# A graph layer on one core: split x kept in DRAM between two stages, DMA transpose in the FFN, and one multiply moved from GpSimd to VectorE

## The diff under test

Stage A's split x goes to a new DRAM tensor from a ring of four buffers; stage B loads it back and has no normalising, turning or splitting of its own. That copy is normalised with the RMS factor as well, so the product with W_comb is multiplied by the factor's reciprocal (`rms`) where it is added up, and the query exponentials need no scale. The product with g_f has two pairs of PSUM banks in turn. The multiply by the reciprocal sums runs on VectorE. In stage C the rows are split first, and SyncE turns the bf16 halves by a DMA transpose.

```diff
 # SyncE, stage A
+                b = s - 4
+                if b.within(NB):
+                    wait(sp, xlo_ready, b.n + 1)
+                    sp.dma_start(split_block(b), xs_a[:, b.ring(4)].rearrange("p h k f -> p (h k f)")).then_inc(xs_stored[b.ring(4)], 16)
 # SyncE, stage B
+                    sp.dma_start(xs_b[:, ld.ring(4)].rearrange("p h k f -> p (h k f)"), split_block(ld)).then_inc(xsb_in[ld.ring(4)], 16)
 # SyncE, stage C
+            def turn_c(s):
+                if s.within(NC):
+                    k = s.ring(2)
+                    wait(sp, chi_ready, s.n + 1)
+                    wait(sp, clo_ready, s.n + 1)
+                    wait(sp, h_ps, (s - 1).of(FK, 1))
+                    sp.dma_start(xs_c[:, k], rows_s[:, k].rearrange("p h j c -> p (h j c)"), transpose=True).then_inc(xt_c[k], 16)
 # GpSimd, stage B
-                    wait(pool, xn_ready, s.n + 1)
+                    wait(pool, xb_in[k], s.of(16, 4) + 16)
-                    wait(pool, q_sums, 2 * t.n + 2)
-                    qv = q_e[0:n, k].rearrange("p (h d) -> p h d", d=DH)
-                    g.tensor_tensor(qv, qv, q_inv[0:n, k].unsqueeze(2).to_broadcast([n, 16, DH]), ALU.mult).then_inc(q_scaled, 1)
 # ScalarE, stage B
-                        ins = sc.copy(xs_b[:, s.ring(2), 0, k]..., psum[k]...)
-                        ins = sc.activation(xn[0:n, k, j], x_r[0:n, b.ring(4), j], ACT.Identity, scale=inv_sd[...], bias=shift[...])
-                    for j in range(J):
-                        ins = sc.activation(q_e[0:n, k, j * P:(j + 1) * P], ..., ACT.Exp, scale=inv_rms[...])
+                    sc.activation(q_e[0:n, k], q_e[0:n, k], ACT.Exp).then_inc(q_exp, 1)
 # ScalarE, stage C
-                    for k in range(2):
-                        ins = sc.copy(xs_c[:, b.ring(2), 0, k], psum[k][:])
+                    sc.copy(rows_s[:, b.ring(2), 0], ln_c[:, b.ring(2)]).then_inc(chi_ready, 1)
 # VectorE, stage A, once per two blocks
-                    v.tensor_copy(inv_sd[:, cols], pow_out[:, k, 0])
-                    v.tensor_copy(inv_rms[:, cols], pow_out[:, k, 1])
-                    v.tensor_copy(shift[:, cols], pr[:, 8]).then_inc(scale_step, 1)
+                    v.reciprocal(rms[:, cols], pow_out[:, k, 1])
 # VectorE, stage B
-                    for h in range(2):
-                        ins = v.tensor_tensor(s_b[...], psum[4 + h]..., x_r[0:n, b.ring(4), sv], ALU.add)
+                    for j in range(J):
+                        ins = v.scalar_tensor_tensor(s_b[0:n, b.ring(4), j], psum[4 + j // 2][...], rms[0:n, bass.ds(b.n * J + j, 1)],
+                                                     x_r[0:n, b.ring(4), j], ALU.mult, ALU.add)
-                    for k in range(2):
-                        ins = v.tensor_tensor(part(xs_b[:, s.ring(2), 1, k]), part(psum[k][:]), part(xs_b[:, s.ring(2), 0, k]), ALU.subtract)
+                    wait(dve, q_sums, 2 * b.n + 2)
+                    qv = q_e[0:n, k].rearrange("p (h d) -> p h d", d=DH)
+                    v.tensor_tensor(qv, qv, q_inv[0:n, k].unsqueeze(2).to_broadcast([n, 16, DH]), ALU.mult).then_inc(q_scaled, 1)
 # VectorE, stage C
-                        ins = v.tensor_tensor(xs_c[:, b.ring(2), 1, h], psum[h][:], xs_c[:, b.ring(2), 0, h], ALU.subtract)
+                    v.tensor_tensor(rows_s[:, b.ring(2), 1], ln_c[:, b.ring(2)], rows_s[:, b.ring(2), 0], ALU.subtract).then_inc(clo_ready, 1)
 # TensorE, stage B: the 8 transposes of xn go; stage C: the 8 transposes of ln_c go
-                            ins = t_.transpose(psum[k][...], xn[...], ident[0:n, 0:n])
-                    wait(pe, mix_used, b.n)
+                    wait(pe, mix_used, (b - 1).n)
+                        o = psum[MIX[b.ring(2)] + j // 2][...]          # MIX = (6, 0)
-                            ins = t_.transpose(psum[k][...], ln_c[...], ident[:])
+                    wait(pe, xt_c[kk], s.of(16, 2) + 16)
```

More of the change, by code:

```diff
@@ L153, in graph_layer @@
         g_f = sb("g_f", [P, C])
-        inv_sd = sb("inv_sd", [P, COLS])
-        inv_rms = sb("inv_rms", [P, COLS])
-        shift = sb("shift", [P, COLS])
+        rms = sb("rms", [P, COLS])
         agg_row = sb("agg_row", [P, COLS], I32)
@@ L186, in graph_layer @@
         xr = la(4, J, C)
-        xs_a = la(2, 2, 2, BLOCK, dt=BF16)
+        xs_a = la(4, 2, 2, BLOCK, dt=BF16)
         e_t = la(2, BLOCK)
@@ L244, in graph_layer @@
         lb(4, J, C)
-        xn = lb(2, J, C)
         s_b = lb(4, J, C)
-        xs_b = lb(2, 2, 2, BLOCK, dt=BF16)
+        xs_b = lb(4, 2, 2, BLOCK, dt=BF16)
         q_e = lb(2, BLOCK)
@@ L298, in graph_layer @@
         ln_c = lc(2, J, C)
-        xs_c = lc(2, 2, 2, BLOCK, dt=BF16)
+        xs_c = lc(2, 2 * J * 2, P, dt=BF16)
+        rows_s = lc(2, 2, J, C, dt=BF16)
         h_f = lc(4, BLOCK)
@@ L306, in graph_layer @@
         agg_tab = nc.dram_tensor("agg_tab", [TABLE, C], F32, kind="Internal").ap()
+        xs_tab = nc.dram_tensor("xs_tab", [NB, P, 4 * BLOCK], BF16, kind="Internal").ap()
         row_tab = nc.dram_tensor("row_tab", [NB * BLOCK, 4], F32, kind="Internal").ap()
@@ L376, in graph_layer @@
         xb_in = [sem(f"xb_in{k}") for k in range(4)]
-        xn_ready = sem("xn_ready")
+        xs_stored = [sem(f"xs_stored{k}") for k in range(4)]
+        xsb_in = [sem(f"xsb_in{k}") for k in range(4)]
         idx_ready = sem("idx_ready")
         ag_in = [sem(f"ag_in{k}") for k in range(4)]
-        xbt_ready = sem("xbt_ready")
-        bhi_ready = sem("bhi_ready")
-        blo_ready = sem("blo_ready")
         q_ready = sem("q_ready")
@@ L420, in graph_layer @@
         ln_ready = sem("ln_ready")
-        ct_ready = sem("ct_ready")
+        xt_c = [sem(f"xt_c{k}") for k in range(2)]
         chi_ready = sem("chi_ready")
@@ L458, in x_block, with split_block @@
             return t[bass.ds(rows, n * J), :].rearrange("(p j) c -> p j c", j=J)
+        def split_block(s):
+            return xs_tab[bass.ds(s.n, 1)].rearrange("o p f -> p (o f)")
         LOOP_A = (4, 4 + (NB - 6 - 4) // 4 * 4)
@@ L462, in graph_layer @@
         LAST_B = NB + 5
+        MIX = (6, 0)
         LOOP_C = (4, 4 + (NC - 3 - 4) // 4 * 4)
@@ L507, in load_a @@
                     sp.dma_start(x_r[0:rows_of(s), s.ring(4)], x_block(x_d, s)).then_inc(x_in[s.ring(4)], 16)
-            run_steps(sp, 0, NB - 1, *LOOP_A, load_a)
+                b = s - 4
+                if b.within(NB):
+                    wait(sp, xlo_ready, b.n + 1)
+                    sp.dma_start(split_block(b), xs_a[:, b.ring(4)].rearrange("p h k f -> p (h k f)")).then_inc(xs_stored[b.ring(4)], 16)
+            run_steps(sp, 0, NB + 3, *LOOP_A, load_a)
             sp.wait_ge(stage_a_done, 1)
+            for k in range(4):
+                sp.wait_ge(xs_stored[k], 16 * len(range(k, NB, 4)))
             def traffic_b(s):
@@ L528, in _ @@
             sp.dma_start(row_tab.rearrange("(b p j) k -> p b (j k)", p=P, j=J), stat2[:].rearrange("p (b j) k -> p b (j k)", j=J)).then_inc(params_stored, 16)
+            def turn_c(s):
[5 more added lines that the diff above has]
+                    sp.dma_start(xs_c[:, k], rows_s[:, k].rearrange("p h j c -> p (h j c)"), transpose=True).then_inc(xt_c[k], 16)
+            for n in range(NC):
+                turn_c(Step(None, n))
         @block.gpsimd
@@ L708, in step_a @@
                     wait(act, xt_ready, s.n + 1)
-                    wait(act, keys_ready, (s - 1).n)
+                    wait(act, keys_ready, (s - 3).n)
+                    wait(act, xs_stored[s.ring(4)], s.of(16, 4))
                     for k in range(2):
-                        ins = sc.copy(xs_a[:, s.ring(2), 0, k].rearrange("p (j r) -> p j r", j=J)[:, :, 0:n],
+                        ins = sc.copy(xs_a[:, s.ring(4), 0, k].rearrange("p (j r) -> p j r", j=J)[:, :, 0:n],
                                       psum[k][:].rearrange("p (j r) -> p j r", j=J)[:, :, 0:n])
@@ L718, in step_a @@
                     pr = pair[:, k4 // 2]
-                    wait(act, scale_step, b.of(5, 2) + 5)
+                    wait(act, scale_step, b.of(4, 2) + 4)
                     wait(act, x_in[k4], b.of(16, 4) + 16)
@@ L798, in step_b @@
                     for j in range(J):
-                        ins = sc.activation(sq_junk[0:n, j], psum[6 + j // 2][0:n, j % 2 * C:(j % 2 + 1) * C], ACT.Square,
+                        ins = sc.activation(sq_junk[0:n, j], psum[MIX[b.ring(2)] + j // 2][0:n, j % 2 * C:(j % 2 + 1) * C], ACT.Square,
                                             accum_out=sumsq[0:n, b.ring(4), j:j + 1])
@@ L825, in step_c @@
                 if b.within(NC):
-                    wait(act, ct_ready, b.n + 1)
-                    wait(act, h_ps, (b - 1).of(FK, 1))
-                    for k in range(2):
-                        ins = sc.copy(xs_c[:, b.ring(2), 0, k], psum[k][:])
-                    ins.then_inc(chi_ready, 1)
+                    wait(act, ln_ready, b.n + 1)
+                    wait(act, xt_c[b.ring(2)], b.of(16, 2))
```

(52 more changed lines are left out.)

27 lines of the change are left out of this document (2 added, 25 removed).

## The computation

```python
xn = layernorm(x)                                   # (50000, 256)
# graph part: messages over 12500 edges, summed by receiver
msgs = embed[node_type][src] * ((edge_attr @ W_dist + b_dist) * cut(edge_weight))
g = concat([xn, segment_sum(msgs, dst)], 1) @ W_comb + b_comb
# linear attention over all nodes; heads of 32
xq = rmsnorm(xn, g_pre)                             # x / |x| * g * 16
q, k, v = split(xq @ w_qkv, 3)
q = softmax(q, over the 32 channels of a head) * 32**-0.5
k = softmax(k, over all nodes, with 4 memory slots)
m = rmsnorm((k v^T applied to q) @ w_out + b_out, g_out)
x1 = x + g + m + xn
# FFN for the 24999 nodes with the largest router weight
ln = layernorm(x1);  w = ln @ wr + br;  sel = top_k(w)
out = x1 + ln;  out[sel] += w[sel] * (gelu(ln[sel] @ w1 + b1) @ w2 + b2)
```

## The kernel as it stood

| | before |
|---|---|
| median of 3 runs | 3325.18 us (3324.78 to 3325.89) |
| the profiled execution's own time | 3326.94 us |
| its span | 3325.0 us |
| mean granted clock | 0.908 |
| busy: PE, VectorE (DVE), ScalarE (ACT), GpSimd (POOL) | 2701.8, 2621.3, 1839.6, 2139.6 us |

### Profiler output for the unedited kernel

How to read it: one execution, slowest core, us unless ns; L and a number is a source line. 1 busy time by engine, 2 the same in 40 slices (tenths; PEclk the granted TensorE clock), 3 DMA queues, 4 the chain that set the end, 5 groups by cost and what they waited for, 6 DMA issues and landing times.

```text
span 3325.0 us, 75443 instructions
## 1 busy us (share of the span) xinstructions
PE 2701.8 (81%) x18500; PEld 2030.0 (61%) x18500; DVE 2621.3 (79%) x8528; ACT 1839.6 (55%) x4816; POOL 2139.6 (64%) x1646
## 2 busy tenths in 40 slices
PE   5588888888877777777777771459999999999998
PEld 1466666666666666666666661236766667766666
DVE  7588888888589999999999996756666666666664
ACT  0466666666578898898889882003233322233221
POOL 1577777777688888888888871015555555555552
PEclk6799999999888888898889895559999999999999
DMA  8744444444356656566566653001111111111110
GB/s 245 63 103 98 103 104 96 103 102 98 78 117 143 141 135 147 134 140 144 134 147 136 139 125 64 0 13 41 49 49 48 51 49 46 49 48 49 51 50 32
DMA packets 192194, 304.64 MB, mean 92 GB/s; under 512 B 60461, under 2 KB 138606, under 8 KB 191998
## 3 DMA queue, kind: packets, MB, share of 16 engines
q0 software_dynamic: 106624, 128.86, 20.4%
q1 hardware_dynamic: 60126, 161.65, 16.3%
q10 hardware_dynamic: 25376, 13.31, 2.3%
HBM read 200.04 MB, written 103.85 MB: 91 GB/s over the span
## 4 chain that ended last, share of the span: by engine, by line
PE 39%; DVE 26%; issue 17%; ACT 6%; DMA 5%; DVEq 3%; POOL 2%; ACTq 1%; POOLq 0%; SPq 0%
PE bank L1399 37%; DVE area L1106 4%; DVE area L1126 3%; DVE area L1143 2%; DMA area<-in_L_gnn_embed_table,area 2%; DVE area L1179 2%; DVE area L1133 2%; DMA area<-in_node_type,area 2%; ACT area L809 1%; DVE area L943 1%; ACT area L799 1%; PE bank L1618 1%; DVEq L449 1%; ACT area L723 1%; DMA slot_tab<-area 1%
## 5 line engine op out<-in xcount | busy, mean ns | idle before, releaser
L618 POOL DMA_INDIRECT area<-agg_tab,area x392 | 632.8, 1614 | 121.5 <-issue 103.7
L823 ACT ACTIVATE area<-bank,b_c 128x512 f32<-128x512 f32 x392 | 269.6, 688 | 721.8 <-PE bank L1399 720.6
L651 POOL DMA_INDIRECT area<-layer_out,area x196 | 208.5, 1064 | 501.9 <-issue 284.7
L1399 PE MATMUL bank<-area,w_s 128*128 128x512 bf16 x2352 | 519.5, 381 | 7.0 <-issue 4.4
L1399 PE MATMUL bank<-w_s,area 128*128 128x256 bf16 x4704 | 521.4, 273 | 0.0
L1399 PE MATMUL bank<-g_f,area 128*128 128x256 f32 (+1 forms) x784 | 271.7, 507 | 289.5 <-DVE area L1106 289.5
L1399 PEld LDWEIGHTS bank<-w_s,area 128*128 128x128 bf16 x4704 | 460.3, 98 | 52.9
L1399 PEld LDWEIGHTS bank<-area,w_s 128*128 128x128 bf16 x2352 | 230.9, 98 | 277.6 <-issue 12.8
L1399 PE MATMUL bank<-area 128*128 128x256 f32 (+5 forms) x1678 | 337.3, 319 | 71.2 <-DVE area L901 29.1
L1399 PEld LDWEIGHTS bank<-g_f,area 128*128 128x128 f32 (+1 forms) x784 | 187.8, 251 | 336.8 <-issue 229.9
L1399 PEld LDWEIGHTS bank<-area 128*128 128x128 f32 (+3 forms) x1678 | 247.5, 167 | 144.8 <-issue 65.4
(11 more groups left out here) (293 smaller groups left out, 6040.0 us busy)
## 6 DMA issues: line engine op xcount, KB each, us to landing
area<-in_x SPq DMA_DIRECT2D x194, 512.0 KB, 4.1
layer_out<-area SPq DMA_DIRECT2D x97, 512.0 KB
agg_tab<-area ACTq DMA_DIRECT2D x1, 12800.0 KB, 59.8
area<-agg_tab,area POOLq DMA_INDIRECT x392, 4.7
area<-layer_out,area POOLq DMA_INDIRECT x196, 2.8
area<-row_tab,area POOLq DMA_INDIRECT x196, 2.4
layer_out<-area POOLq DMA_INDIRECT x196, 2.4
area<-in_edge_attr SPq DMA_DIRECT2D x1, 2744.0 KB
```

The costliest lines, as they stand in the source:

```text
L618: g.indirect_dma_start(x_r[:, k, j], None, agg_tab, bass.IndirectOffsetOnAxis(ap=idx_b[:, k, j:j + 1], axis=0), bounds_check=TABLE - 1, co ...
L651: g.indirect_dma_start(g_r[:, k, j], None, out, bass.IndirectOffsetOnAxis(ap=row_c[:, k, j:j + 1], axis=0), bounds_check=N - 1, oob_is_err ...
L823: sc.activation(h_f[:, m % 4], psum[2 + m % 4][:], ACT.Gelu_apprx_tanh, bias=b1_c[:, m:m + 1]).then_inc(h_act, 1)
L1399: return t_.matmul(o, lhs, rhs, start=first, stop=last)
```

## Expected

The prediction took VectorE to bound stage B and TensorE stage C. From 3325 us it summed -93 (stage B), -51 (stage C transposes), +10 (stalls) and +4 (stage A) to 3195 us, between 3120 and 3320.

## On the chip

Change in run time: -3.1%.

| | before | after |
|---|---|---|
| median | 3324.98 us (4 runs, 3323.98 to 3325.89) | 3223.77 us (4 runs, 3218.11 to 3225.74) |
| ratio | | 0.9693, 95% interval 0.9676 to 0.971 |
| span of the profiled execution | 3325.0 us | 3223.2 us |
| mean granted clock | 0.908 | 0.906 |
| PE, DVE, ACT, POOL busy | 2701.8, 2621.3, 1839.6, 2139.6 | 2591.3, 2506.2, 1485.4, 2048.7 |

A forecast was written before the change was run, and what follows sets the result against it.

The forecast's parts named there:

- the largest term: Stage B: VectorE's work shrinks, counted at 0.95 us per block, 98 blocks, giving -93 us.
- Stage A's term: Stage A: fewer small VectorE copies, but a 512 KB store per block lengthens indirect gathers; +4 us with the last stores' drain.
- stage C's: Stage C: eight TensorE transposes per block go, -51 us, and the DMA transpose brings 10 us of stalls.
- hold-up by GpSimd: Stage B: VectorE's 128x4 TENSOR_SCALAR, stretched to 1.02 us during GpSimd's multiply, should need about 0.2; some 0.8 us come back.
- VectorE's relief: Stage B: 1.28 + 0.8 - 0.65 - 0.36, about 1.05 us per block saved on VectorE.
- the four terms of VectorE: Stage B, per block: second split 1.28 and stretched instruction 0.8 us saved; multiply 0.65 and longer L1097 work 0.36 us added.
- a reserve of 0.1 us: Stage B: 0.95 instead of about 1.05 us per block counted, as GpSimd is nearly as full as VectorE.
- ScalarE and TensorE lose work there too, off the path: Stage B: work taken from ScalarE and TensorE was given no gain in the sum.
- -51 us for the transposes: Stage C: TensorE's eight transposes go, 1.04 us per block over 49 blocks, if the DMA transpose hides.
- +10 for stalls: Stage C: the DMA transpose fits only tightly behind the w2 matmuls, so 10 us of stalls are counted.
- The room for the transfer: Stage C: about 5.3 us left for the DMA transpose while w2 keeps TensorE busy; a plain 512 KB load takes 4.1.
- The feared case: Stage C: a DMA transpose of 11 us instead of 4 makes TensorE wait 280 us in all; about 3460 us.

## Review

### Why the prediction was right, and which of its terms were off

The forecast was 3195 us, between 3120 and 3320; the kernel took 3223.8 against 3325.0 us. Direction, range and the largest term held. Stage A's term was too kind by 26 us and stage C's by about 19; stage B gave 5 us more than forecast, and the stretches ahead of stage A and between A and B became 12 us shorter, for which the forecast had no term.

**The main cause is stage B, which fell from 1079.9 to 981.6 us, because two engines that bound it were relieved at once: VectorE of the second split and of a hold-up by GpSimd, GpSimd of its multiply.** The forecast put VectorE's relief at 1.05 us per block, held back 0.1 because GpSimd would be nearly as full, and expected -93 us; it was -98.3. The runs show that the split's part alone is worth less than half of its work, and the two parts together more than their sum:

| edit of the kernel before | stage B, us | median, us |
|---|---|---|
| none | 1079.9 | 3325 |
| multiply moved to VectorE | 1055.3 | 3299.3 |
| second split's lower half nearly gone | 1031.1 | 3275.7 |
| both | 985.9 | 3227.4 |
| the whole change | 981.6 | 3223.8 |

The last two rows lie close by a balance, not because the kernels are alike. Beside the two edits the whole change costs VectorE some 0.37 us per block (from 1.21 to 1.58 us by starts, 36 us in all) for multiplying by `rms`, and has ScalarE's relief and the second pair of banks against it. With both halves of the split nearly gone and the multiply moved, without that cost, stage B took 962.4 us.

With the split's lower half gone alone, VectorE lost about 104 us of work and 49 came back: GpSimd's four gathers, its multiply, its power and the short gaps between them then filled 698.8 of 700 us. With both edits 94 came back, 21 more than the two apart. From the changed kernel's side, putting the multiply back on GpSimd cost 35.5 us of stage B, not the 26 us that VectorE's instructions add up to; GpSimd's busy time and short waits then filled 699.2 of 700 us.

That stage B came out so near the forecast is in part luck. By starts the four terms of VectorE give 1.20 (split) + 0.88 (hold-up) - 0.61 (multiply) - 0.37 = 1.10 us per block, and 1.01 came. So a reserve of 0.1 us had the right size, but its reason did not hold: in the changed kernel GpSimd was not nearly as full as VectorE, it waited for VectorE for 80.1 of 700 us. What VectorE lost instead is in part a gap of 0.16 us per block ahead of the four instructions with `rms`, 11.2 us in the window, where 2.3 us had been ahead of the additions in their place:

```profile
DVE area L1086 <- issue: 11.2, 68, 0.2
```

**The hold-up was read rightly.** The forecast took a 128x4 TENSOR_SCALAR, 1.02 us long exactly while GpSimd multiplied for 1.04 us, as an instruction that waits inside itself. With the multiply moved alone, its median fell from 1.018 to 0.163 us. The Trainium skill, "SBUF — State Buffer", section "Who interferes with whom", has VectorE's tensor_scalar among the operations that can take a port pair shared with GpSimd, and whoever comes second waits for the other's whole instruction; for GpSimd's multiply the trace agrees (held until 1500.40, the multiply's end being 1500.37). The forecast's busy times gave 0.8 - 0.65 = 0.15 us per block for this part, the starts give 0.27, and stage B gave 0.25.

**"ScalarE and TensorE lose work there too, off the path" was too simple.** ScalarE's busy time fell by 3.6 us per block (from 9.96 to 6.37, the window's busy share times the block's 11.13 and 10.12 us). The sum lost little by ignoring it, but ScalarE is the third bound: with the two edits above and ScalarE's load kept, ScalarE was busy for 687.51 of 700 us, and relieving it by some 0.76 us per block took another 23.5 us from stage B in the profiled executions, 17 us by the medians. And the forecast left out that the product with g_f gets two pairs of PSUM banks in turn. With one pair, the changed kernel took 3246.2 us, stage B 21.8 us more: TensorE then starts that product only when VectorE has read the one before, and ScalarE's squares and the power come late. TensorE's granted clock in stage B was also lower there, 0.84 against 0.88, and how much of the 21.8 us that made was not tried.

**Stage C: -51 us for the transposes and +10 for stalls were both too kind; about -43 and +20 came.** The forecast took the eight transposes at their merged busy time, 1.04 us. By starts, the w2 matmuls followed the w1 matmuls 11.24 us apart (2605.27 to 2616.51) and 10.35 us after the change (2608.95 to 2619.30): 0.89 us. From the start of w2 to that of the next w1 it took 10.48 us in every block before, and 10.69 us in the mean after (10.48 to 11.13), so TensorE stands for some 0.21 us per block behind the DMA transpose. About 0.67 are left, 30.2 us over the stage with its first blocks. The 0.21 us add up to 10 us over the stage, as the forecast counted for stalls. The room for the transfer was read well too: 5.3 us forecast, 5.17 us measured from the issue to the end of TensorE's w2 matmuls (2603.53 to 2608.70). The transfer itself took 5.19 us, not the 4.1 us of a plain load, so nothing was left over. The other 10 us were missed, and they lie in the stage's first blocks, where no w2 matmuls cover the transfer: there TensorE stood for 10.37 us before the second block, where 4.36 us had been, and the way from stage B to stage C, in which that wait lies, grew by 8 us. With stage C alone taken back the kernel took 3246.5 us, so stage C as a whole is worth 21 to 23 us, not 41. The lines of that second block, first before, then after the change:

```profile
2256.18 12.21 PE L1399 MATMUL bank<-area,w_s 128*128 128x512 bf16 x48 [4.36 <-issue]
```

```profile
2179.33 1.94 SPq L546 DMA_TRANSPOSE area<-area  x1
2184.56 1.89 PE L1381 MATMUL bank<-area,w_s 128*128 128x512 bf16 x4 [10.37 <-DMA area<-area]
```

The feared case, a transpose of 11 us, did not come: 5.19 us, and 5.59 us in another block, compare with 4.1 us for a plain 512 KB load before, and 5.7 us in the changed kernel. The Trainium skill, "Advanced Engine Details and Errata", section "X-Bar Transpose (TRN2)", says that transpose DMAs are as fast as regular ones here; the trace agrees within that spread.

**Stage A: +4 us was forecast, +30.4 came (+24 to +30 in the four kernels that have the changed stage A).** This term failed most. The forecast said that the store lengthens the indirect gathers that stage A waits for, and priced it at almost nothing. With the store alone added to the kernel before, stage A grew by 23.2 us and the kernel took 3347.4 us, so the store is the cause. But the gather of the embeddings hardly got slower: its median from issue to landing was 2.8 us before, 2.9 with the store alone and 3.0 in the changed kernel, the longest 2.9, 5.4 and 4.8 us. What grew more is GpSimd's wait, ahead of each scatter-add of messages, for the scatter-add before it to land: from 1.6 us in 700 to 49.7 with the store alone and 51.9 in the changed kernel. What GpSimd issues behind it, the next gathers too, then starts later. VectorE had no slack there: it already waited 41.5 us in 46 places for a gather, and these waits became 59.1 us with the store and 72.8 us in the changed kernel. How the loss divides between late issues and slow landings was not tried.

### What to carry to other kernels

Before you price the relief of the fullest engine, add up the next one's busy time with its unavoidable gaps: GpSimd at 86% busy was full. Price an instruction by the distance to the next start on its engine, not by its busy time. And where a stage already waits for small gathers and has scatter-adds that wait for one another, a 512 KB transfer per block is not free although the DMA engines are only 42% busy: here it cost 0.24 us per block.

### What the runs showed of the hardware that was not expected

- GpSimd's power on 128x8 elements, 1.7 us long, did not hold up the VectorE instructions beside it, unlike its multiply on 128x512. In the kernel before, the power began at 1500.62 and ran for 1.71 us, and in that time VectorE ran a TENSOR_SCALAR of 0.17 us and two-input instructions of 0.41 us, their usual lengths (172 ns in the median of 98, and 401 ns in the mean of 248 in the window). By the section of the Trainium skill's "SBUF — State Buffer" named above, a VectorE instruction with two SBUF inputs contends with a GpSimd instruction that reads SBUF; for this power the trace does not agree:

```profile
1500.62 1.71 POOL L631 TENSOR_TENSOR area<-area,half_neg 128x8 f32<-128x8 f32 x1 [0.24 <-DVE area L1166]
...
1500.73 0.41 DVE L1179 CUSTOM_DVE_ANT_0 area<-area,wr_r 128x256 f32<-128x256 f32 x1
...
1501.31 0.17 DVE L1172 TENSOR_SCALAR stat<-area 128x4 f32 x1 [0.16 <-DVE area L1179]
```

- The hold-up goes both ways. With both halves of the split nearly gone, the median of the TENSOR_SCALAR was 1.342 us and its longest 2.089 us, against 1.018 and 1.456 us before, and GpSimd's multiply took 1.468 us in the median instead of 1.044. With the lower half alone nearly gone the multiply took 1.411 us, but the TENSOR_SCALAR 0.985 us. So the hold-up does not simply grow with what is taken from VectorE.

```profile
L1166 DVE TENSOR_SCALAR area<-area x100: 159/1342/2089, 920.5 to 1960.4; 128x4 f32<-128x4 f32 x100
```

- The change brought many small packets: those under 512 bytes rose from 60461 to 165517. Nearly all of the new ones are the transposes': with stage C alone taken back 63597 are left, so 101920 belong to the 49 transposes, 2080 each. Stage C's DMA share was 0.17 without them and 0.30 with them.
